# A linear-attention layer with its FFN on one core: the loop over heads written out, and the squares of o moved behind the first level of a slot

## Chip, core and metric

The kernel runs on one core of one Trainium2 chip. The metric is the device time of one execution in microseconds. Engines are named as in the profile: PE is TensorE, DVE VectorE, ACT ScalarE, POOL GpSimd, SP SyncE.

## What is computed

The reference is one transformer block on x of 4 sequences x 512 positions x 256 features in fp32. Its attention part has 16 heads of width 128:

```python
q = short_conv(h @ Wq, cq); k = short_conv(h @ Wk, ck)      # 4 taps, then silu
v = short_conv(h @ Wv, cv); w = l2norm(short_conv(h @ Ww, cv))
g = log_sigmoid(h @ Wf1 @ Wf2); beta = sigmoid(h @ Wb)
# per head, over t: two gated states
Sk = Sk * exp(g)[None, :] + k[:, None] * (beta * w)[None, :]
Sv = Sv * exp(g)[:, None] + (beta * w)[:, None] * v[None, :]
o  = softmax(q @ Sk * scale) @ Sv
o  = o * rsqrt(mean(o * o) + eps) * norm_w * sigmoid(h @ Wg1 @ Wg2 + bg2)
x  = layernorm(x + o_all_heads @ Wo)
x  = layernorm(x + down(silu(gate(x)) * up(x)))   # int8 weights, 1024 wide
```

## The kernel before

Work is cut into 64 **units**: one unit is one head (16) with one sequence (4) of 512 positions, held as four chunks of 128. The scan over time is done as a tree of 9 levels: products of decays over blocks of 1, 2, 4, ... positions, the last two levels across chunks.

The units run through a software pipeline. A **slot** n works on up to four units at once: `u1` is unit n (projections, convolutions, silu, forget gate), `u2` is unit n-1 (keys against queries, the scores by levels into `V_ps`), `u3` is unit n-2 (softmax, the way back through the levels with `W` and `mix_ps`, then o), `u4` is unit n-3 (normalisation, gate, output projection, sum into `acc`). There are 67 slots, 0 to 66; from 3 to 63 all four units are at work.

Each engine has its own program, written by hand as a sequence per slot, and the engines meet only through semaphores that count up. `Unit.count(per, k)` gives the count that an earlier step of this unit has reached. `slots(eng, heads, seqs)` (L53 to 62) yields slots 0 to 3 written out (`head is None`, counts are Python numbers), then `eng.Fori(1, heads)` with four slots in its body (the counts are computed from the loop's register on the engine's sequencer and waited for with a register), then slots 64 to 66 written out. So a turn of the loop is a head: slots 4 to 7, 8 to 11, and so on to 60 to 63. All four compute engines have this loop (PE, DVE, ACT, POOL). SP has a loop of its own that loads each head's weights.

In written-out slots `s.edge` is true, and PE first waits for some sixteen counts that say that all earlier slots are finished (L1199 on).

The order inside a slot that the change touches:

- **DVE**: the negative row maximum of the scores of u3 (L1055, `mx`), the first DVE instruction of a slot; then for levels 2 to 6 of u2 a product of decays (L519, `tot`), a copy (L458, `U`) and two products (L466, `wT`), and `U_top` (L453); then three convolution steps each for two branches (L473), the nine levels with `V_ps` (L548 to L560), the masked copies into A2 (L587), the conversions of values, four additions to `acc` (L540), and at the end the copies and products of levels 0 and 1 of u1 (again L458, L466). In the first slot of a head L1049 copies the head's filter coefficients before L1055.
- **ACT**: in the first slot of a head the high part of three weight matrices (L902, `w_hi`); tanh of the output gate of u4 (L911, `tg`); four exponentials (L365), each with an accumulator read; taps (L346) and copies out of PSUM; for r in 0 to 8 the work beside the levels; last o out of PSUM (L973, `oN`), V (L978), tanh and plus one (L355, L359) of u1, and the four squares of o of u3 with their sums (L985). The squares' elements are written to `unused_chunk(c)`, a part of A that no one reads; only the sums `ssqo` are used.
- **POOL**: `w_lo` (L815, first slot of a head, after `w_hi`); four small instructions of 128x4 elements that make the scale of o of u4 from its sums, the softmax's sums Z and an exponent of -0.5 (L823 to L830, `rms`); seven pairs of a product into W (L311, after PE's `mix_ps`) and a product into A_lev (L840); then the silu products of q and k of u1 (L499, L503, `qk`; L503 is a pair).
- **PE**: projection of v for u2, projection of w for u1 (both L594; the second waits for `tg`, which frees its PSUM bank, and for `w_lo`), transposes of the exponentials (L708), keys against queries (L702), the first mix products (L669, L681), the forget-gate projection (L1246), then level by level.

Of the kernel before, what the change touches and what calls it, by code (L numbers as in the profile page):

```python
# [10 lines left out]
ALU = mybir.AluOpType  # L11
ACT = mybir.ActivationFunctionType
AX_X = mybir.AxisListType.X

P = 128
# [22 lines left out]
class Slot:  # L38


    def __init__(self, head, off, units):
        def unit(lag):
            if head is None and not 0 <= off - lag < units:
                return None
            return Unit(head, off - lag)

        self.u1, self.u2, self.u3, self.u4 = (unit(lag) for lag in range(4))
        self.edge = head is None
        self.n = off
        self.j = off % 4  # L50


def slots(eng, heads, seqs):  # L53

    units = heads * seqs
    for n in range(seqs):
        yield Slot(None, n, units)
    with eng.Fori(1, heads) as h:
        for j in range(seqs):
            yield Slot(h, j, units)  # L60
    for n in range(units, units + 3):
        yield Slot(None, n, units)


def wait(eng, sem, value):

    if not isinstance(value, int) or value > 0:
        eng.wait_ge(sem, value)


def build(nc, x, Wq, Wk, Wv, Ww, cq, ck, cv, Wf1, Wf2, Wb, Wg1, Wg2, bg2, norm_w, Wo,
# [14 lines left out]
    with ExitStack() as ctx:  # L86
        def sb(name, shape, dt=F32):
            return stacks[-1].enter_context(nc.sbuf_tensor(name, shape, dt))
# [77 lines left out]
        A2 = sb("A2", [P, C, P])  # L166
        oN = sb("oN", [P, T])

        ssqo = sb("ssqo", [P, 2, C])
        rms = sb("rms", [P, 2, C])  # L170
        tg = sb("tg", [P, T])
# [206 lines left out]
        def evac_UT(act, u2, i):  # L378

            act.wait_ge(UT_ps_ready, u2.count(6, i + 1))  # L380
            if i == 0:
                wait(act, KV_ps_ready, u2.count(1, 0))
                dst, src = UT_top[:, 0:2, :], tr_ps[:, 0:2 * P].rearrange("p (c m) -> p c m", c=2)
            elif i == 1:
                dst, src = UT_top[:, 2:5, :], tr_ps[:, 0:3 * P].rearrange("p (c m) -> p c m", c=3)
            else:
                wait(act, V_ps_ready, u2.count(9, (0, 0, 4, 6)[i - 2]))
                n = T // 2 * len(UT_LEVELS[i - 2])
                dst, src = UT[:, i % 2, 0:n], tr_ps[:, 0:n]
            nc.scalar.activation(dst, src, ACT.Copy).then_inc(UT_done, 1)  # L390
# [388 lines left out]
        def _(pool):  # L779
# [27 lines left out]
            pool.wait_ge(mask_ready, 3 + 8 * IN_CHUNK)  # L807
            pool.wait_ge(const_ready, 4)

            for s in slots(pool, H, B):  # L810
                u1, u2, u3, u4 = s.u1, s.u2, s.u3, s.u4
                if u1 and s.j == 0:

                    pool.wait_ge(high_done, 2 * u1.h + 1)
                    nc.gpsimd.tensor_tensor(w_lo[:, 0:3], w_raw[:, 0:3], w_hi[:, 0:3].bitcast(F32), ALU.subtract)\  # L815
                        .then_inc(low_done, 1)
                if u4:

                    r = rms[:, u4.par % 2, :]
                    z = Z[:, u4.par, :]  # L820
                    wait(pool, acc_done, u4.count(4, -4))
                    pool.wait_ge(a_done, u4.count(4, 4))
                    nc.gpsimd.tensor_tensor(r, z, z, ALU.mult).then_inc(rms_step, 1)  # L823
                    pool.wait_ge(rms_step, u4.count(4, 1))
                    nc.gpsimd.tensor_tensor(r, r, consts[:, 2, :], ALU.mult).then_inc(rms_step, 1)
                    pool.wait_ge(rms_step, u4.count(4, 2))
                    pool.wait_ge(osq_done, u4.count(4, 4))
                    nc.gpsimd.tensor_tensor(r, r, ssqo[:, u4.par % 2, :], ALU.add).then_inc(rms_step, 1)
                    pool.wait_ge(rms_step, u4.count(4, 3))
                    nc.gpsimd.tensor_tensor(r, r, consts[:, 1, :], ALU.pow).then_inc(rms_step, 1)  # L830
                for i in range(IN_CHUNK):
                    lev = IN_CHUNK - 1 - i
                    if u3:
                        grow_W(pool, u3, i)
                    if u2:
                        if i == 0:
                            wait(pool, V_ps_ready, u2.count(9, 0))
                            pool.wait_ge(A_done, u2.count(4, 4))
                        dst = A_lev[:, lev].rearrange("p c (n l) -> p c n l", l=1 << lev)
                        nc.gpsimd.tensor_tensor(dst, diag_after_odd(lev), mask_cols(lev), ALU.mult)\  # L840
                            .then_inc(Alev_done, 1)
                if u3:
                    grow_W_ends(pool, u3)
                if u1 and s.j == 0:
                    pool.wait_ge(high_done, 2 * u1.h + 2)
                    nc.gpsimd.tensor_tensor(w_lo[:, 3], w_raw[:, 3], w_hi[:, 3].bitcast(F32), ALU.subtract)\
                        .then_inc(low_done, 1)
                if u1:

                    f = fac[:, u1.par, :]  # L850
                    pool.wait_ge(wN_step, u1.count(4, 4))
                    nc.gpsimd.tensor_tensor(f, ssq[:, u1.par % 2, :], consts[:, 0, :], ALU.add).then_inc(fac_step, 1)
                    pool.wait_ge(fac_step, u1.count(3, 1))
                    nc.gpsimd.tensor_tensor(f, f, consts[:, 1, :], ALU.pow).then_inc(fac_step, 1)
                    silu_qk(pool, u1, 1)
                    pool.wait_ge(fac_step, u1.count(3, 2))
                    if s.n == 0 and s.edge:
                        pool.wait_ge(beta_step, 2 + NT)
                    bt = beta[:, u1.par * C:(u1.par + 1) * C, bass.ds(u1.h, 1)].rearrange("p c o -> p (c o)")
                    nc.gpsimd.tensor_tensor(f, f, bt, ALU.mult).then_inc(fac_step, 1)  # L860
                    silu_qk(pool, u1, 2)
# [15 lines left out]
        def _(act):  # L877
# [15 lines left out]
            act.wait_ge(small_in, 16 * 5)  # L893
            nc.scalar.activation(bg2_sb[:, :], bg2_sb[:, :], ACT.Copy, scale=0.5).then_inc(gbias_set, 1)

            for s in slots(act, H, B):
                u1, u2, u3, u4 = s.u1, s.u2, s.u3, s.u4
                if u1 and s.j == 0:

# [39 lines left out]
                for r in range(LEVELS):  # L939
                    if u2 and r in (0, 2, 4, 5):  # L940
                        evac_UT(act, u2, (2, 2, 3, 3, 4, 5)[r])
                    if u1 and r == 1:
                        tap(act, u1, 1)
                    if u1 and r == 3:
# [33 lines left out]
                    nc.scalar.activation(V[:, :], V_ps[:, :], ACT.Copy).then_inc(V_done, 1)  # L978
                if u1:
                    tanh(act, u1, 2)  # L980
                if u3:

                    act.wait_ge(oN_done, u3.count(1, 1))
                    for c in range(C):
                        nc.scalar.activation(unused_chunk(c), oN[:, c * P:(c + 1) * P], ACT.Square,  # L985
                                             accum_out=ssqo[:, u3.par % 2, c:c + 1]).then_inc(osq_done, 1)

            act.wait_ge(ffn["q_in"], 48)
            for i, dst in enumerate((wg_r, wu_r, wd_r)):
# [29 lines left out]
        def _(dve):  # L1019
# [20 lines left out]
            dve.wait_ge(mask_ready, 3 + 8 * IN_CHUNK)  # L1040
            dve.wait_ge(const_ready, 4)

            for s in slots(dve, H, B):
                u1, u2, u3, u4 = s.u1, s.u2, s.u3, s.u4
                if u1 and s.j == 0:

# [118 lines left out]
        def _(pe):  # L1165
# [33 lines left out]
            last.then_inc(first_ps, 1)  # L1199
            pe.wait_ge(beta_step, 2)  # L1200

            for s in slots(pe, H, B):
                u1, u2, u3, u4 = s.u1, s.u2, s.u3, s.u4
                if s.edge:

# [177 lines left out]
```

## Time and profile before

| | us |
|---|---|
| median of 3 runs | 2337.76 (2333.8 to 2338.34) |
| profiled execution | 2341.29 |
| its span in the trace | 2339.6 |
| PE busy | 2040.0 (87%), 12192 matmuls |
| DVE busy | 1966.1 (84%), 4955 instructions |
| ACT busy | 1208.3 (52%), 3359 |
| POOL busy | 1114.0 (48%), 1741 |

The span is the time from the first to the last instruction of one profiled execution. Busy time is the union of an engine's instructions; register arithmetic, branches and waits of the sequencer are not in it. A slot starts, for the reader of the trace, at L1055: slot 3 at 130.42 us, slot 4 at 163.18, slot 8 at 294.29, slot 64 at 2115.91. From there on the last units and the FFN follow.

### The profile page before, as it was taken

To read this page: it belongs to the slowest core of one execution; us is meant where nothing else is said; L and a number is where in the kernel's file an instruction comes from. 1 tells how busy PE (TensorE), PEld (TensorE's weight loads), DVE (VectorE), ACT (ScalarE), POOL (GpSimd) and SP (SyncE) were. 2 spreads that over 40 slices of the span, in tenths; PEclk is the share of its full clock that TensorE was granted. 3 is DMA by queue.
4 is the path that set the end of the run, shared out by engine and by line. 5 is a ranking of instruction groups with operands and counts; after the bars stand their busy time and mean duration, and the time that the engine had idled before them with its cause. 6 is when DMAs were issued, how large, how long until landed. Compare 5 with 4: busy or idle time off the path is not lost.

```text
span 2339.6 us, 48157 instructions
## 1 busy us (share of the span) xinstructions
PE 2040.0 (87%) x12192; PEld 1652.6 (71%) x12192; DVE 1966.1 (84%) x4955; ACT 1208.3 (52%) x3359; POOL 1114.0 (48%) x1741
## 2 busy tenths in 40 slices
PE   7789899898989899898989899898989898997576
PEld 6577777677777777677777777677777677776465
DVE  1899889898989899898989899898989898995555
ACT  2455555555555556554555555555555555553322
POOL 4355545455444554445545454445545454544233
PEclk7899999999999999999999999999999999998688
DMA  2000000000000000000000000000000000000000
GB/s 56 1 11 5 10 4 10 7 6 11 5 12 5 10 4 13 5 8 10 5 12 5 12 5 9 5 10 7 5 13 5 12 5 10 4 5 1 16 18 18
DMA packets 41834, 21.82 MB, mean 9 GB/s; under 512 B 13744, under 2 KB 41520, under 8 KB 41520
## 3 DMA queue, kind: packets, MB, share of 16 engines
q1 hardware_dynamic: 41520, 18.10, 2.9%
q8 instruction: 141, 2.31, 0.4%
q14 instruction: 173, 1.42, 0.2%
HBM read 15.99 MB, written 2.10 MB: 8 GB/s over the span
## 4 chain that ended last, share of the span: by engine, by line
DVE 44%; issue 24%; PE 23%; POOL 3%; ACT 2%; DVEq 2%; DMA 1%; SPq 0%; POOLq 0%; ACTq 0%
DVE conv L473 12%; DVE U L458 5%; PE proj_ps L594 5%; DVE A L587 5%; DVE wT L466 4%; DVE tot L519 3%; DVE wT L483 3%; PE proj_ps L1246 3%; DVE V_ps L560 3%; DVE acc L540 2%; PE work_ps L708 2%; PE V_ps L649 2%; PE V_ps L627 2%; PE mix_ps L681 2%; ACT conv L346 2%
## 5 line engine op out<-in xcount | busy, mean ns | idle before, releaser
L473 DVE SCALAR_TENSOR_TENSOR conv<-proj_ps,coef,conv 128x511 f32<-128x511 f32 (+2 forms) x576 | 422.4, 733 | 64.1 <-ACT conv L346 59.5
L311 POOL TENSOR_TENSOR W<-W,tot 128x256 f32<-128x256 f32 x384 | 256.1, 667 | 368.7 <-PE mix_ps L681 363.1
L840 POOL TENSOR_TENSOR A_lev<-A,masks 128x256 f32<-128x256 f32 x448 | 332.9, 744 | 162.0 <-ACT A L375 162.0
L594 PE MATMUL proj_ps<-hT_hi,w_hi 128*128 128x512 f32 x512 | 238.5, 466 | 108.7 <-issue 47.7
L681 PE MATMUL mix_ps<-W,U 128*128 128x128 f32 x1792 | 309.4, 294 | 13.0 <-POOL W L311 6.3
L649 PE MATMUL V_ps<-A_lev,UT 128*128 128x128 f32 x1792 | 288.7, 284 | 31.7 <-DVE V_ps L560 31.6
L681 PEld LDWEIGHTS mix_ps<-W,U 128*128 128x128 f32 x1792 | 250.7, 191 | 59.9 <-POOL W L311 40.5
L649 PEld LDWEIGHTS V_ps<-A_lev,UT 128*128 128x128 f32 x1792 | 240.0, 191 | 61.0 <-issue 52.1
L587 DVE COPY_PREDICATED A<-masks,mix_ps 128x256 f32<-128x256 uint32 x448 | 269.1, 601 | 6.6 <-PE mix_ps L681 6.6
L390 ACT ACTIVATE UT<-tr_ps 128x512 f32<-128x512 f32 (+1 forms) x256 | 139.3, 544 | 172.8 <-PE tr_ps L618 170.7
L466 DVE TENSOR_TENSOR wT<-wT,tot 128x128 f32<-128x128 f32 x768 | 208.0, 313 | 14.8
L594 PE MATMUL proj_ps<-hT_lo,w_hi 128*128 128x512 f32 x512 | 213.2, 416 | 0.0
L594 PE MATMUL proj_ps<-hT_hi,w_lo 128*128 128x512 f32 x512 | 213.1, 416 | 0.0
L560 DVE TENSOR_TENSOR V_ps<-V_ps,tot 128x256 f32<-128x256 f32 x384 | 168.6, 439 | 52.7 <-PE V_ps L649 52.5
L594 PEld LDWEIGHTS proj_ps<-hT_hi,w_hi 128*128 128x128 f32 x512 | 102.7, 201 | 154.4 <-issue 132.0
L346 ACT ACTIVATE conv<-proj_ps,coef 128x512 f32<-128x512 f32 x192 | 131.2, 683 | 138.9 <-PE proj_ps L594 138.9
L503 POOL TENSOR_TENSOR qk<-th,conv 128x256 f32<-128x256 f32 x128 | 91.0, 732 | 234.1 <-ACT th L359 234.1
L375 ACT ACTIVATE A<-work_ps,fac 128x512 f32<-128x512 f32 (+3 forms) x256 | 128.2, 530 | 125.9 <-PE work_ps L702 125.7
L702 PE MATMUL work_ps<-qk 128*128 128x512 f32 (+3 forms) x512 | 178.2, 450 | 0.9 <-ACT A L375 0.9
L355 ACT ACTIVATE th<-conv 128x512 f32<-128x512 f32 x256 | 161.9, 632 | 26.6 <-DVE conv L473 24.7
L311 POOL TENSOR_TENSOR W<-W,gT 128x256 f32<-128x256 f32 x64 | 54.1, 845 | 236.0 <-PE mix_ps L681 236.0
L458 DVE COPY U<-wT 128x256 f32<-128x256 f32 x448 | 161.2, 360 | 2.3
(181 smaller groups left out, 4868.3 us busy)
## 6 DMA issues: line engine op xcount, KB each, us to landing
acc<-in_L_attn_hidden_states SPq DMA_DIRECT2D x1, 2048.0 KB, 8.4
w_raw<-in_L_attn_Ww SPq DMA_DIRECT2D x16, 128.0 KB, 3.0
w_raw<-in_L_attn_Wq SPq DMA_DIRECT2D x16, 128.0 KB, 2.2
w_raw<-in_L_attn_Wk SPq DMA_DIRECT2D x16, 128.0 KB, 2.3
w_raw<-in_L_attn_Wv SPq DMA_DIRECT2D x16, 128.0 KB, 2.1
wo_raw<-in_L_attn_Wo SPq DMA_DIRECT2D x16, 128.0 KB, 2.0
out_x<-acc SPq DMA_DIRECT2D x4, 512.0 KB, 2.9
wf_head<-in_L_attn_Wf SPq DMA_DIRECT2D x16, 64.0 KB, 1.9
```

The costliest lines, as they stand in the source:

```text
L311: nc.gpsimd.tensor_tensor(w, w, block_tot(u3.par, lev, 0), ALU.mult).then_inc(W_step, 1)
L346: nc.scalar.activation(conv[:, CONV_BUF[i], :], proj_ps[:, CONV_BANK[i], :], ACT.Copy, scale=filt(i, KW - 1)).then_inc(tap_done, 1)
L458: nc.vector.tensor_copy(Ulev(u, lev).rearrange("p (n e l) -> p n e l", e=2, l=L), merged(X, lev))\
L466: nc.vector.tensor_tensor(x_, x_, odd_tot(u.par, lev, e), ALU.mult).then_inc(U_step, 1)
L473: nc.vector.scalar_tensor_tensor(y_, proj_ps[:, CONV_BANK[i], 0:T - back], filt(i, KW - 1 - back), y_, ALU.mult, ALU.add).then_inc(conv_st ...
L560: nc.vector.tensor_tensor(v, v, block_tot(u2.par, lev, 0), ALU.mult).then_inc(V_step, 1)
L587: nc.vector.copy_predicated(dst, mask_cols(lev).bitcast(U32), mix_cols(lev % 2, lev)).then_inc(mix_done, 1)
L594: last = nc.tensor.matmul(dst, w[:, k, :], x_(k), start=(k == 0 and n == 0), stop=(k == KT - 1 and n == 2))
L649: last = nc.tensor.matmul(dst, UT[:, i % 2, at:at + P], A_lev[:, lev, 2 * p:2 * p + 2, :], start=False, stop=True, skip_group_check=True)
L681: last = nc.tensor.matmul(mix_ps[:, half, p * P:(p + 1) * P], Ulev(u3, lev)[:, p * P:(p + 1) * P], after_odd(W[:, p * T // 2:(p + 1) * T / ...
L702: nc.tensor.matmul(work_ps[:, A_BANK[c], c * P:T], qk[:, 1, c * P:(c + 1) * P], qk[:, 0, c * P:T], start=True, stop=True).then_inc(A_ps_re ...
L840: nc.gpsimd.tensor_tensor(dst, diag_after_odd(lev), mask_cols(lev), ALU.mult)\
```

## The change

The loop over heads is gone from the four compute engines. `slots` yields all 67 slots written out, with constant counts; SP keeps its loop. `s.edge`, which turns on PE's extra waits, is now true for slots 0 to 3 and 64 to 66 only, the same slots as before.

ACT's squares of o move from the end of the slot (unit u3) to the next slot (the same unit, now u4), behind the copy of `UT` at r = 0; their elements go to a new buffer `squares`, and the place of the sums follows the unit. POOL's four `rms` instructions move within their slot from its start to behind the third pair of W and A_lev (i = 2).

```diff
-        self.edge = head is None
+        self.edge = head is None and not 3 < off < units

-def slots(eng, heads, seqs):
-    units = heads * seqs
-    for n in range(seqs):
-        yield Slot(None, n, units)
-    with eng.Fori(1, heads) as h:
-        for j in range(seqs):
-            yield Slot(h, j, units)
-    for n in range(units, units + 3):
-        yield Slot(None, n, units)
+def slots(heads, seqs):
+    for n in range(heads * seqs + 3):
+        yield Slot(None, n, heads * seqs)

+        squares = sb("squares", [P, C, P])

 # POOL, in each slot
-                if u4:
-                    ... (wait acc_done, a_done; z*z; *consts; wait osq_done; +ssqo; pow)
                 for i in range(IN_CHUNK):
                     lev = IN_CHUNK - 1 - i
                     if u3:
                         grow_W(pool, u3, i)
                     if u2:
                         ... (A_lev)
+                    if u4 and i == 2:
+                        ... (the same four instructions and waits)

 # ACT, in each slot
                 for r in range(LEVELS):
                     if u2 and r in (0, 2, 4, 5):
                         evac_UT(act, u2, (2, 2, 3, 3, 4, 5)[r])
+                    if u4 and r == 0:
+                        act.wait_ge(oN_done, u4.count(1, 1))
+                        for c in range(C):
+                            nc.scalar.activation(squares[:, c, :], oN[:, c * P:(c + 1) * P], ACT.Square,
+                                                 accum_out=ssqo[:, u4.par % 2, c:c + 1]).then_inc(osq_done, 1)
 ...
                 if u1:
                     tanh(act, u1, 2)
-                if u3:
-                    act.wait_ge(oN_done, u3.count(1, 1))
-                    for c in range(C):
-                        nc.scalar.activation(unused_chunk(c), oN[:, c * P:(c + 1) * P], ACT.Square,
-                                             accum_out=ssqo[:, u3.par % 2, c:c + 1]).then_inc(osq_done, 1)

 # ACT, POOL, DVE, PE
-            for s in slots(eng, H, B):
+            for s in slots(H, B):
```

## Rows read from the trace of the kernel before

**Rows 1.** The page: busy time of the engines, and the chain that ended last.

```profile
PE 2040.0 (87%) x12192; PEld 1652.6 (71%) x12192; DVE 1966.1 (84%) x4955; ACT 1208.3 (52%) x3359; POOL 1114.0 (48%) x1741
...
DVE 44%; issue 24%; PE 23%; POOL 3%; ACT 2%; DVEq 2%; DMA 1%; SPq 0%; POOLq 0%; ACTq 0%
```

**Rows 2.** Busy time by stretch, slot 6. Columns: stretch, length, PE, PEld, DVE, ACT, POOL, PEclk, DMA, GB/s.

```profile
227.50:258.97 31.47, 28.76 (x180) 23.37 (x179) 28.89 (x74) 17.42 (x51) 15.62 (x25) 1.00 0.03 8
```

**Rows 3.** L58, the loop: PE's branch, count, ns min/median/max, first and last start.

```profile
L58 PEldq COMPARE_BRANCH  x15: 83/3544/3965, 289.9 to 2115.4; - x15
```

**Rows 4.** Waits: who waited for whom, us in total, times, longest us.

```profile
PE proj_ps L594 <- ACT tg L911: 46.6, 46, 1.2
...
DVE coef L1049 <- issue: 44.9, 15, 3.6
```

**Rows 5.** Timeline of DVE, starts of slots 3, 4, 6 to 9, 64: start us, us.

```profile
130.42 0.68 DVE L1055 TENSOR_REDUCE mx<-work_ps 128x4 f32<-128x512 f32 x1
...
163.18 0.69 DVE L1055 TENSOR_REDUCE mx<-work_ps 128x4 f32<-128x512 f32 x1
...
227.50 0.68 DVE L1055 TENSOR_REDUCE mx<-work_ps 128x4 f32<-128x512 f32 x1
...
258.97 0.69 DVE L1055 TENSOR_REDUCE mx<-work_ps 128x4 f32<-128x512 f32 x1
...
294.29 0.69 DVE L1055 TENSOR_REDUCE mx<-work_ps 128x4 f32<-128x512 f32 x1
...
326.84 0.69 DVE L1055 TENSOR_REDUCE mx<-work_ps 128x4 f32<-128x512 f32 x1
...
2115.91 0.69 DVE L1055 TENSOR_REDUCE mx<-work_ps 128x4 f32<-128x512 f32 x1
```

**Rows 6.** Timeline of DVE: growth of U in slot 3, ends of slots 3 and 5.

```profile
136.31 0.49 DVE L466 TENSOR_TENSOR wT<-wT,tot 128x128 f32<-128x128 f32 x2
...
161.74 0.28 DVE L458 COPY U<-wT 128x256 f32<-128x256 f32 x1
162.13 0.49 DVE L466 TENSOR_TENSOR wT<-wT,tot 128x128 f32<-128x128 f32 x2
...
226.76 0.29 DVE L458 COPY U<-wT 128x256 f32<-128x256 f32 x1
227.09 0.49 DVE L466 TENSOR_TENSOR wT<-wT,tot 128x128 f32<-128x128 f32 x2
```

**Rows 7.** Timelines of DVE and POOL around the starts of slots 7, 8 and 4.

```profile
260.23 0.83 DVE L458 COPY U<-wT 128x256 f32<-128x256 f32 x1
...
295.03 1.93 DVE L458 COPY U<-wT 128x256 f32<-128x256 f32 x1
...
259.48 1.42 POOL L503 TENSOR_TENSOR qk<-th,conv 128x256 f32<-128x256 f32 x2 [3.96 <-ACT th L359]
...
294.92 1.88 POOL L815 TENSOR_TENSOR w_lo<-w_raw,w_hi 128x768 fp32r<-128x768 f32 x1 [2.48 <-ACT w_hi L902]
...
162.71 1.42 POOL L503 TENSOR_TENSOR qk<-th,conv 128x256 f32<-128x256 f32 x2 [3.54 <-ACT th L359]
```

**Rows 8.** Timelines of ACT and POOL, slots 3 and 7; in brackets the idle before.

```profile
145.77 0.69 ACT L346 ACTIVATE conv<-proj_ps,coef 128x512 f32<-128x512 f32 x1 [2.23 <-PE proj_ps L594]
...
148.05 0.66 POOL L311 TENSOR_TENSOR W<-W,tot 128x256 f32<-128x256 f32 x1 [2.13 <-PE mix_ps L681]
...
260.86 0.26 POOL L823 TENSOR_TENSOR rms<-Z 128x4 f32<-128x4 f32 x1
...
261.82 1.01 POOL L830 TENSOR_TENSOR rms<-rms,consts 128x4 f32<-128x4 f32 x1
```

**Rows 9.** Timelines of DVE and POOL: first W product in slots 2 and 7.

```profile
101.49 0.68 DVE L1055 TENSOR_REDUCE mx<-work_ps 128x4 f32<-128x512 f32 x1
...
107.32 0.84 POOL L311 TENSOR_TENSOR W<-W,gT 128x256 f32<-128x256 f32 x1 [5.91 <-PE mix_ps L681]
...
266.43 0.85 POOL L311 TENSOR_TENSOR W<-W,gT 128x256 f32<-128x256 f32 x1 [3.60 <-PE mix_ps L681]
```

More of the change, by code:

```diff
@@ L808, in _ @@
             pool.wait_ge(const_ready, 4)
-            for s in slots(pool, H, B):
+            for s in slots(H, B):
                 u1, u2, u3, u4 = s.u1, s.u2, s.u3, s.u4
@@ L816, in _ @@
                         .then_inc(low_done, 1)
-                if u4:
[L819 to L830, printed above, removed]
                 for i in range(IN_CHUNK):
@@ L841, in _ @@
                             .then_inc(Alev_done, 1)
+                    if u4 and i == 2:
+                        r = rms[:, u4.par % 2, :]
+                        z = Z[:, u4.par, :]
+                        wait(pool, acc_done, u4.count(4, -4))
+                        pool.wait_ge(a_done, u4.count(4, 4))
+                        nc.gpsimd.tensor_tensor(r, z, z, ALU.mult).then_inc(rms_step, 1)
+                        pool.wait_ge(rms_step, u4.count(4, 1))
+                        nc.gpsimd.tensor_tensor(r, r, consts[:, 2, :], ALU.mult).then_inc(rms_step, 1)
+                        pool.wait_ge(rms_step, u4.count(4, 2))
+                        pool.wait_ge(osq_done, u4.count(4, 4))
+                        nc.gpsimd.tensor_tensor(r, r, ssqo[:, u4.par % 2, :], ALU.add).then_inc(rms_step, 1)
+                        pool.wait_ge(rms_step, u4.count(4, 3))
+                        nc.gpsimd.tensor_tensor(r, r, consts[:, 1, :], ALU.pow).then_inc(rms_step, 1)
                 if u3:
@@ L894, in _ @@
             nc.scalar.activation(bg2_sb[:, :], bg2_sb[:, :], ACT.Copy, scale=0.5).then_inc(gbias_set, 1)
-            for s in slots(act, H, B):
+            for s in slots(H, B):
                 u1, u2, u3, u4 = s.u1, s.u2, s.u3, s.u4
@@ L1041, in _ @@
             dve.wait_ge(const_ready, 4)
-            for s in slots(dve, H, B):
+            for s in slots(H, B):
                 u1, u2, u3, u4 = s.u1, s.u2, s.u3, s.u4
@@ L1200, in _ @@
             pe.wait_ge(beta_step, 2)
-            for s in slots(pe, H, B):
+            for s in slots(H, B):
                 u1, u2, u3, u4 = s.u1, s.u2, s.u3, s.u4
```

## Prediction

> **What bounds the kernel now.** I read the page first. VectorE (DVE) and TensorE (PE) are both busy over 80% of the span, and the chain that ended last is 44% DVE and 24% "issue" [rows 1]. A share over the span hides stages, so I cut the span by one instruction that every slot has once on DVE: the row maximum of L1055, the first DVE work of a slot. In an ordinary looped slot of 31.47 us DVE is busy 28.89 us, ACT 17.42, POOL 15.62 [rows 2]. DVE's own order carries the slot; ACT and POOL have room.
>
> Then the slot lengths, from one L1055 to the next [rows 5]. Third slot of a turn of the loop: 258.97 - 227.50 = 31.47 us. Fourth, which has the jump back at its end: 294.29 - 258.97 = 35.32. First slot of the next turn: 326.84 - 294.29 = 32.55. Sixty slots, from 163.18 to 2115.91, take 1952.73 us, 32.55 each. So a turn pays twice: 3.8 us at the jump (other turns somewhat less) and about 1.1 in its first slot. The first is explained by PE's compare-and-branch of L58, 83 ns at its shortest and 3544 ns in the median of 15 [rows 3]; DVE loses 44.9 us before L1049 in 15 "issue" waits, 3.0 each [rows 4].
>
> The second I take to be a collision. In slot 8 the DVE copy at 295.03 takes 1.93 us and ends 0.16 after POOL's 1.88 us subtraction w_lo (L815, 294.92 to 296.80). In slot 7 the same copy (260.23, 0.83 us) ends at 261.06, 0.16 after POOL's pair of products qk (L503), 259.48 to 260.90 [rows 7]. Undisturbed this copy takes 0.29 [rows 6]. So a DVE instruction that works in SBUF and starts beside a large POOL instruction ends when that one does.
>
> **The loop written out.** It removes the jump and the sequencer's arithmetic for the counts. PE's extra waits of the edge slots are kept out of slots 4 to 63. What is a written-out slot worth? The kernel before has a full one, slot 3 (all four units at work). Its last DVE work, L466 at 162.13, ends at 162.62; in the looped slot 5 the L1055 behind it starts 0.08 before that end (227.09 + 0.49 = 227.58 against 227.50) [rows 5, 6]. So without the loop's entry slot 3 would be 162.54 - 130.42 = 32.12 us long, which is 0.65 longer than 31.47. The constants are no gift. One place where it is seen: from the copy L458 to the product L466 it is 162.13 - 161.74 = 0.39 us written out and 227.09 - 226.76 = 0.33 looped [rows 6]; other self-waits of DVE lie the same way. I take slot 3 as the model since it comes from the same lines with the same constant waits, though PE's edge waits stand in it.
>
> Slot 3 also shows something that is not yet in its own length. POOL's qk pair behind it starts at 162.71, 0.17 after the point where the next L1055 would be, against 259.48 - 258.97 = 0.51 in the loop [rows 5, 7]: DVE ends its slot later, POOL does not. The pair takes 1.42 us, so the blocked copy then ends 0.17 + 1.42 + 0.16 = 1.75 after L1055, not 2.09: 0.34 less in every slot. A written-out slot in the middle: 32.12 - 0.34 = 31.78 us.
>
> First slot of a head: w_lo (1.88 us) now follows straight behind the qk pair (nothing stops POOL at the jump), from about 1.6 to 3.5 after L1055, and holds the next DVE product until 3.6 where it would end at 1.75 + 0.05 + 0.29 = 2.1. That is +1.5 us, once a head; in the loop the stall at the jump had let the qk pair pass while DVE stood. The small copy L1049 (0.17 us) shifts L1055 into time that DVE waits anyway.
>
> Sum over the sixty slots: 15 x (4 x 31.78 + 1.5) = 1929.3, against 1952.7: -23.4 us. Slot 3 itself, 163.18 - 130.42 = 32.76 with the loop's entry, becomes 32.12: -0.6. Together -24.0.
>
> **Squares of o.** They leave the end of a slot (L985, behind tanh) for the place behind the first level. What they free: tanh of the gate can follow at once, and PE stood 46.6 us for it in 46 cases over the span, 1.0 each [rows 4]. But that PE work is early in a slot, and its next meeting with DVE is the projection of the forget gate (L1246), for which PE waits on DVE's convolution in any case; with no such wait the 1.0 us would count in full. So I count 0 for it. Where they go: ACT idles 2.23 us before L346 at 145.77 in slot 3, waiting for PE [rows 8]; four squares with read-outs take under 1.3 us there. Hidden; without that hole 1.3 us on the way to the convolution. The new buffer costs no time.
>
> **rms on POOL,** moved behind the third pair of level products. The four small steps last from 260.86 to 261.82 + 1.01 = 262.83, 1.97 us, and the hole before the fourth W product is 2.13 us (148.05) [rows 8]. It fits with 0.1 to spare; waiting for osq_done is covered, since the squares end over a microsecond earlier. Queued behind it are W and A_lev, for which PE and then DVE wait; the excess I bound between 0 and 1.97 us a slot (no cover at all), and take 0. The result is read by DVE near the end of the slot. In the last slot the new order may add about 1 us of tail, bounds -1 to +3; I take 0.
>
> A rule bears on the wait ahead of L311. The Trainium skill ("SBUF — State Buffer", Who interferes with whom) says that VectorE and GpSimd arbitrate for a shared pair of ports under an exclusive lock and whoever issues first blocks the other for a whole instruction, and names two-input VectorE work, copies and tensor_scalar as able to contend. The ends 0.16 us after POOL's in rows 7 agree for the first two; no row shows tensor_scalar. By the rule without exception the first rival below is what happens, since U_top (L453, tensor_scalar) stands right behind L466.
>
> **Rivals.**
> (a) *Earlier W meets DVE's growth of U.* With the squares gone, ACT starts its exponentials as soon as the maximum is there, as in slot 2, which has no gate; there POOL's W product (L311) starts at 107.32, 5.83 us after L1055 at 101.49 [rows 9], where slot 7 has it at 266.43, 7.46 after. The last growth products stand at 136.31 - 130.42 = 5.89 and about 6.10 in slot 3, ending 6.38 [rows 6]; less 0.34 they start at 5.55 and 5.76. So POOL comes 0.07 behind the start of the last one: free by a hair. Should it come before (or should U_top behind it block too), DVE loses POOL's 0.84 + 0.16 less the 0.3 that it would have taken, about 0.7 us, in the 45 slots that are not first of a head (there w_lo delays W as well). +31.5 - 24 = +7.5: 2349 in the profile, 2345 as a median. It decides from L311 starting under 5.8 us after L1055. For it: the margin. Against it: U_top has one SBUF input.
> (b) *Constant waits cost nothing,* slot 3's surplus being PE's edge waits and the start of the kernel. A slot then is 31.47, and 15 x (4 x 31.47 + 1.5) = 1910.7: -42, 2296. Against it: the surplus builds up on DVE step by step.
> (c) *The qk pair keeps its 0.51.* Slots of 32.12: 15 x (128.5 + 1.5) = 1950, -3: 2335, no change.
> (d) *The change does not do what it says:* a long straight program stalls on loading its code, as the jump does. The loop's middle slots cross as much code without a stall, 31.47 each, so I give it little; at one PE stall of 3.5 us per head nothing of the gain is left.
>
> **How the numbers follow.** The profiled execution is 2341.3 us (span 2339.6), 3.5 above the median of 2337.8. -24.0 on the median is 2313.8; I say 2314. Forecast 0.55 (own range 2304 to 2322), (a) 0.20, (b) 0.10, (c) 0.10, (d) and the rest 0.05. A measurement of this kernel can tell about 0.2%, 4.7 us, from no change. Faster: forecast, (b) and a part of (c), 0.68. Slower: most of (a) and (d), 0.18. Same: 0.14. The range takes in (a) and (c) and a part of (b): 2296 to 2346.
>
> **What would show it.** No branch and no 3 us "issue" on any engine from slot 4 to 63; clock without a dip each fourth slot. Slots of 31.8, first slots of a head 33.3, with w_lo ending 0.15 before a DVE product of some 1.8 us. L466 0.39 to 0.40 behind L458 everywhere. POOL's qk pair 0.15 to 0.2 behind L1055, L311 near 5.85, the fourth W product not later against L1055 than 17.3. The forecast is wrong if slots are under 31.5 (then (b)), or if one of the last growth instructions lasts 0.9 us or more, (a).

## The result: 2.6% slower, where 1% faster was forecast

The changed kernel takes 2398.26 us (median of 4, 2393.94 to 2399.33), the kernel before 2336.47 beside it (4, 2333.80 to 2338.34): ratio 1.0262, 95% interval 1.0244 to 1.0280. The time lies outside the range. The profiled execution took 2393.94 us with a span of 2392.2. Executions over 1.5% above the fastest of the same kernel count as slow and enter no ratio; of the kernels below only e11 has such executions, three of its four.

Line numbers are those of the kernel named. In the changed kernel DVE's row maximum, the start of a slot, is L1050, and other lines too stand a little higher than before. A *stand* is one unbroken piece of idle time of PE; a *half-clock stretch* is a stretch in which the granted clock is 1.2 GHz instead of 2.4.

### The profile after

The page of the changed kernel: busy time of the engines, and the chain by engine.

```profile
PE 2060.1 (86%) x12192; PEld 1665.2 (70%) x12192; DVE 1975.0 (83%) x4955; ACT 1217.4 (51%) x3359; POOL 1119.2 (47%) x1741
...
DVE 54%; PE 24%; issue 14%; POOL 3%; ACT 3%; DVEq 1%; DMA 1%; SPq 0%; POOLq 0%; ACTq 0%
```

Against [rows 1] "issue" fell from 24 to 14% of the chain. The jump is gone: DVE has no "issue" wait before its copy of the coefficients any more (44.9 us before, [rows 4]), and PE's longest before a projection at L589 is 0.4 us. That accounts for only a part of the ten points; the rest was not traced. And PE is busy 20 us longer with the same 12192 instructions. An engine that does the same work in more busy time has been slowed, and that points at its clock.

Busy time by stretch in the changed kernel: slots 9 and 10, then slot 9 cut in three. Columns as in [rows 2]; the eighth is the granted clock.

```profile
327.48:361.38 33.90, 30.27 (x181) 24.50 (x180) 28.37 (x74) 17.71 (x51) 15.79 (x25) 0.95 0.00 1
361.38:393.65 32.27, 28.62 (x181) 23.14 (x180) 29.14 (x74) 17.75 (x52) 15.78 (x25) 1.00 0.03 8
327.48:337.70 10.22, 7.74 (x38) 5.02 (x37) 9.53 (x29) 6.45 (x18) 2.34 (x3) 1.00 0.00 1
337.70:341.20 3.50, 3.50 (x15) 3.12 (x14) 1.89 (x5) 1.86 (x4) 0.63 (x1) 0.51 0.00 0
341.20:361.38 20.18, 19.03 (x132) 16.36 (x131) 16.95 (x42) 9.40 (x29) 12.82 (x21) 1.00 0.00 1
```

Slot 9 is 1.63 us longer than its neighbour and has a stretch at the lower level of the clock (0.51 of 2.4 GHz, so 1.2); slot 10 has none. The clock samples of the trace give 39 such stretches in slots 4 to 63, together 136.5 us; the kernel before has 15 (78.5 us), all at the jump or in a first slot. The new ones, 3.4 us each as a rule, begin 8.6 to 10.5 us after L1050, in 34 of the 45 slots that are not first of a head. Those 34 take 34.07 us on average, the 11 without 32.31, and the 15 first slots 33.25: together 2012.6 against 1952.7.

What comes just ahead of the stretch? PE's timeline in slot 9 after, at the forget-gate projection (L1241); in brackets the idle time before.

```profile
332.98 0.81 PE L697 MATMUL work_ps<-qk 128*128 128x384 f32 x2
334.45 0.30 PE L613 MATMUL tr_ps<-ident,U_top 128*128 128x128 f32 x1 [0.66 <-DVE U_top L448]
334.59 0.27 PE L613 MATMUL tr_ps<-ident,wT 128*128 128x128 f32 x1
336.68 1.10 PE L1241 MATMUL proj_ps<-f1T,wf_head 128*128 128x512 f32 x2 [1.82 <-DVE conv L468]
337.61 0.45 PE L697 MATMUL work_ps<-qk 128*128 128x128 f32 x2
337.85 0.84 PE L613 MATMUL tr_ps<-ident,wT 128*128 128x128 f32 x3
```

The same place in the same slot of the kernel before.

```profile
333.64 0.81 PE L702 MATMUL work_ps<-qk 128*128 128x384 f32 x2
334.29 0.27 PE L618 MATMUL tr_ps<-ident,U_top 128*128 128x128 f32 x1
334.40 0.27 PE L618 MATMUL tr_ps<-ident,wT 128*128 128x128 f32 x1
335.42 1.12 PE L1246 MATMUL proj_ps<-f1T,wf_head 128*128 128x512 f32 x2 [0.75 <-DVE conv L473]
336.38 0.39 PE L702 MATMUL work_ps<-qk 128*128 128x128 f32 x2
336.60 0.49 PE L618 MATMUL tr_ps<-ident,wT 128*128 128x128 f32 x3
```

PE now stands 0.66 + 1.82 us within three microseconds where it stood 0.75, and the three transposes behind the projection take 0.84 us instead of 0.49. Over the span, waits of the changed kernel (total, times, longest):

```profile
PE proj_ps L1241 <- DVE conv L468: 96.9, 58, 1.8
...
PE tr_ps L613 <- DVE U_top L448: 30.7, 46, 1.2
...
DVE V_ps L548 <- PE V_ps L622: 73.7, 54, 2.7
```

And their counterparts in the kernel before, beside the 46.6 us for tg of [rows 4], which no longer exist:

```profile
PE proj_ps L1246 <- DVE conv L473: 40.4, 56, 1.9
...
DVE V_ps L553 <- PE V_ps L627: 22.9, 54, 2.0
```

PE was handed its 1.0 us per slot early, as the forecast said, and spends it waiting for DVE's convolution, as the forecast also said. Then DVE waits 50 us more for PE, whose work around and behind the projection runs at half clock. In e3 below, where the stretches are gone, the same wait is 26.7 us.

The second row, U_top, is another matter. POOL, then DVE, in slot 10 after:

```profile
367.23 0.93 POOL L306 TENSOR_TENSOR W<-W,gT 128x256 f32<-128x256 f32 x1 [4.21 <-PE mix_ps L676]
```

```profile
366.98 0.49 DVE L461 TENSOR_TENSOR wT<-wT,tot 128x128 f32<-128x128 f32 x2
367.50 0.74 DVE L448 TENSOR_SCALAR U_top<-wT,tot 128x128 f32<-128x128 f32 x1
368.17 2.30 DVE L468 SCALAR_TENSOR_TENSOR conv<-proj_ps,coef_v,conv 128x511 f32<-128x511 f32 x3
```

The W product of [rows 9] starts 5.85 us after L1050, where 5.83 was expected. It leaves the growth products alone and hits the tensor_scalar behind them: U_top ends 0.08 us after the product does. It lasts over 0.6 us in 44 of 64 slots after, in none before (0.29 each).

### The profile page after: what moved, and what is told of

The parts are those of the page before. It is cut to its first block, busy times and chain, and to the rows that moved or that the text cites. A ratio compares the mean times of both kernels' runs of the same rounds, so it can differ in the third digit from the quotient of the medians.

```text
span 2392.2 us, 41372 instructions
## 1 busy us (share of the span) xinstructions
PE 2060.1 (86%) x12192; PEld 1665.2 (70%) x12192; DVE 1975.0 (83%) x4955; ACT 1217.4 (51%) x3359; POOL 1119.2 (47%) x1741
## 4 chain that ended last, share of the span: by engine, by line
DVE 54%; PE 24%; issue 14%; POOL 3%; ACT 3%; DVEq 1%; DMA 1%; SPq 0%; POOLq 0%; ACTq 0%
DVE conv L468 14%; DVE wT L461 7%; PE proj_ps L589 6%; DVE A L582 6%; DVE U L453 6%; DVE acc L535 4%; PE proj_ps L1241 3%; PE V_ps L622 3%; DVE V_ps L555 3%; DVE wT L478 3%; PE mix_ps L676 3%; DVE vT L487 2%; DVE tot L514 2%; PE tr_ps L613 2%; ACT conv L341 2%
## 5 line engine op out<-in xcount | busy, mean ns | idle before, releaser
L306 POOL TENSOR_TENSOR W<-W,tot 128x256 f32<-128x256 f32 x384 | 261.0, 680 | 297.3 <-PE mix_ps L676 290.4
L676 PEld LDWEIGHTS mix_ps<-W,U 128*128 128x128 f32 x1792 | 258.6, 196 | 87.8 <-issue 70.7
L589 PE MATMUL proj_ps<-hT_hi,w_hi 128*128 128x512 f32 x512 | 227.6, 445 | 46.0 <-POOL w_lo L810 36.5
L461 DVE TENSOR_TENSOR wT<-wT,tot 128x128 f32<-128x128 f32 x768 | 213.4, 319 | 41.3 <-DVE U L453 1.4
L589 PE MATMUL proj_ps<-hT_lo,w_hi 128*128 128x512 f32 x512 | 205.9, 402 | 0.0
L589 PE MATMUL proj_ps<-hT_hi,w_lo 128*128 128x512 f32 x512 | 205.9, 402 | 0.0
L697 PE MATMUL work_ps<-qk 128*128 128x512 f32 (+3 forms) x512 | 184.2, 464 | 0.4 <-ACT A L370 0.4
L1241 PE MATMUL proj_ps<-f1T,wf_head 128*128 128x512 f32 x128 | 87.3, 770 | 96.9 <-DVE conv L468 96.9
L453 DVE COPY U<-wT 128x256 f32<-128x256 f32 x448 | 166.5, 372 | 0.0
```

What stands on the lines that cost most here:

```text
L306: nc.gpsimd.tensor_tensor(w, w, block_tot(u3.par, lev, 0), ALU.mult).then_inc(W_step, 1)
L453: nc.vector.tensor_copy(Ulev(u, lev).rearrange("p (n e l) -> p n e l", e=2, l=L), merged(X, lev))\
L461: nc.vector.tensor_tensor(x_, x_, odd_tot(u.par, lev, e), ALU.mult).then_inc(U_step, 1)
L589: last = nc.tensor.matmul(dst, w[:, k, :], x_(k), start=(k == 0 and n == 0), stop=(k == KT - 1 and n == 2))
L676: last = nc.tensor.matmul(mix_ps[:, half, p * P:(p + 1) * P], Ulev(u3, lev)[:, p * P:(p + 1) * P], after_odd(W[:, p * T // 2:(p + 1) * T / ...
L697: nc.tensor.matmul(work_ps[:, A_BANK[c], c * P:T], qk[:, 1, c * P:(c + 1) * P], qk[:, 0, c * P:T], start=True, stop=True).then_inc(A_ps_re ...
```

## Experiments

The ratios are against runs of the kernel before on the same chip; each kernel ran on one of several chips. "Other slots" are the second to fourth slots of a head; "stretches" are those at half clock in slots 4 to 63; the last column is the mean stand of PE ahead of the forget-gate projection, in second, third and fourth slots (one number where they agree). Slot lengths are means of the profiled execution.

| kernel | us (median) | ratio, 95% | first slots | other slots | stretches | stand at L1241 |
|---|---|---|---|---|---|---|
| before | 2336.47 | 1 | 32.75 | 32.48 | 15 | 0.75, 0.74, 0.50 |
| changed | 2398.26 | 1.0244 to 1.0280 | 33.25 | 33.64 | 39 | 1.82 |
| e1_unroll_only | 2328.38 | 0.9954 to 0.9979 | 33.91 | 31.83 | 13 | 1.10, 1.11, 0.87 |
| e2_loop_squares | 2410.47 | 1.0258 to 1.0346 | 33.93 | 33.71 | 40 | 1.78, 1.79, 1.67 |
| e3_after_filler | 2339.22 | 1.0002 to 1.0022 | 33.31 | 32.37 | 11 | 0.27, 0.29, 0.29 |
| e4_unroll_rms | 2330.11 | 0.9959 to 0.9984 | 34.05 | 31.83 | 14 | 1.10, 1.11, 0.87 |
| e5_wait_order | 2289.65 | 0.9759 to 0.9847 | 33.21 | 31.21 | 5 | 0.65, 0.66, 0.41 |
| e6_early_low | 2255.98 | 0.9641 to 0.9673 | 30.38 | 31.53 | 0 | 0.65, 0.66, 0.41 |
| e7_after_tap_first | 2358.58 | 1.0079 to 1.0139 | 33.25 | 32.59 | 21 | 1.82, 1.81, 1.80 |
| e8_loop_squares_filler | 2366.79 | 1.0118 to 1.0152 | 33.88 | 32.74 | 15 | 0.26, 0.26, 0.15 |
| e9_half_filler | 2345.35 | 1.0027 to 1.0053 | 33.27 | 32.50 | 12 | 1.05 |
| e10_tap_filler | 2324.70 | 0.9934 to 0.9967 | 33.33 | 31.97 | 9 | 0.29, 0.29, 0.27 |
| e11_squares_on_best | 2326.98 | | 30.33 | 33.09 | 30 | 1.72, 1.73, 1.58 |
| e12_best_filler | 2273.66 | 0.9715 to 0.9753 | 30.56 | 31.89 | 0 | 0.20, 0.20, 0.06 |

### The parts of the change alone

**e1_unroll_only**: the changed kernel with squares (below) and rms back at their old places.

```diff
-                    if u4 and r == 0:
-
-                        act.wait_ge(oN_done, u4.count(1, 1))
...
+                if u3:
+
+                    act.wait_ge(oN_done, u3.count(1, 1))
```

> The loop written out alone; squares of o and rms stay where they were before. Theory A (the squares' move lets TensorE run ahead, it then stands 1.8 us before the forget-gate projection, and its clock is halved for 3.4 us in most slots): here the idle time before that projection stays near 0.7 us, no half-clock stretch in slots 5 to 63, slots of 31.8 us, 33.3 for the first of a head, in all about 24 us under before: 2313. Theory B (the straight program itself costs: constant waits, loading code): slots of 33 us and more as in the changed kernel, about 2390. No dips but slots of 32.1 would mean that the qk pair did not move against DVE: 2335.

It gained 8 us. The other slots are 31.83 on average, most of them 31.75 to 31.92, where the sum had 31.78: the model from slot 3 holds. What is missing is in the first slots, 33.91 instead of 33.28, and 13 of these 15 have a half-clock stretch 4 us after L1050, in the stretch where PE waits for w_lo. 15 x 0.63 = 9.5 us, and 45 x 0.05 = 2.3: together the 11.9 by which 60 slots (1941.2) miss the sum of 1929.3. The profiled executions differ by 15.2 us, the medians by 8 only: e1's profiled one is 2 us under its median, the one of before 5 over the 2336.5. The rest of what is missing to 24 lies in that.

**e2_loop_squares**: the loop kept, only squares and rms moved.

> The loop is kept; squares and rms are moved as in the changed kernel. Theory A: TensorE idles 1.3 to 1.8 us before the forget-gate projection, half-clock stretches appear in the middle slots of a head as well, slots of 32 to 33.5 instead of 31.4, in all 30 to 60 us over before: 2365 to 2395. Theory B: the squares are hidden, within 5 us of before.

Even slower than the whole change, with 40 stretches, 25 of them in second and third slots. Ten of its 15 second slots have one (33.44 us; 31.82 without), and all 15 third slots (33.68). With e4 below, the harm comes with the squares' place, looped or not (with rms moved too in both). The fourth slots stood 1.67 us too, with nothing ahead of it for U_top, and none of the 15 has a stretch there; theirs are at the jump.

**e4_unroll_rms**: e1 with rms alone at its new place.

> The loop written out and rms on GpSimd moved, the squares at the end of a slot as before. Theory A: the same as the loop written out alone, within 4 us (about 2313), since rms fits into a hole of GpSimd. If the new place of rms delays the fourth W product and what hangs on it, it is slower than the loop written out alone by up to 60 x 2 us.

No difference from e1 (other slots 31.83 in both). The step of the forecast that counted 0 for rms stands, and the squares, or the squares together with rms, are left as the cause.

### Is it the stand that halves the clock?

**e3_after_filler**: the changed kernel with work for PE in its stand, in the other slots.

```diff
+                if u1 and u2 and u3 and s.j:
+                    wait(pe, mix_done, u3.count(7, -1))
+                    for _ in range(14):
+                        nc.tensor.transpose(mix_ps[:, 1, 0:P], ident[:, :], ident[:, :])
                 if u1:
```

> The changed kernel with 14 idle transposes of the identity (their output is not used) on TensorE in front of the forget-gate projection, in all slots but the first of a head, some 1.5 us of the 1.8 us in which it stood. Theory A: no half-clock stretch in those slots, all of them near 32.3 us as the undisturbed ones of the changed kernel, in all 2396 - 60 = 2338. Theory B, or if the clock is only a companion of the delay: no gain, or slower by what the extra work takes.

PE's timeline in slot 10 of this kernel:

```profile
368.03 0.30 PE L613 MATMUL tr_ps<-ident,U_top 128*128 128x128 f32 x1 [0.66 <-DVE U_top L448]
368.17 0.27 PE L613 MATMUL tr_ps<-ident,wT 128*128 128x128 f32 x1
368.27 1.69 PE L1240 MATMUL mix_ps<-ident 128*128 128x128 f32 x14
370.25 1.10 PE L1245 MATMUL proj_ps<-f1T,wf_head 128*128 128x512 f32 x2 [0.29 <-DVE conv L468]
371.19 0.38 PE L697 MATMUL work_ps<-qk 128*128 128x128 f32 x2
371.41 0.49 PE L613 MATMUL tr_ps<-ident,wT 128*128 128x128 f32 x3
```

Fourteen transposes that compute nothing take 59 us off the kernel. The projection itself starts no earlier against L1050 (9.20 us in slot 9 after, 9.20 here), so the filler let no other work start earlier; what changed is that PE is busy in its stand, and the clock behind it. DVE's wait of 73.7 us for V_ps fell to 26.7. Stretches in the other slots go from 34 to 1. The 0.66 us ahead of U_top's transpose is still there, and so is the longer slot: 32.34 where there is no stretch.

**e9_half_filler**: 7 transposes instead of 14, which leaves 1.05 us of the stand.

> The changed kernel with 7 idle transposes instead of 14 ahead of the forget-gate projection, so that about 1.05 us of the stand of 1.82 us is left, as in the kernel with only the loop written out (1.10 us, no low stretch in slots 1 to 3). Theory A (the length of the stand decides): no or hardly any low stretches in slots 1 to 3, slots 32.3, total 2338 to 2345. Rival (all that TensorE idled ahead of it counts too, U_top's .5 us included): low stretches in some of these slots, 2350 to 2380.

Four of 45 other slots have a stretch, against 34 with the full stand and 1 with 0.29 us. 2345 us, at the top of what was expected of the stand's length. The rival isn't out: e1's stands of 1.1 us in 30 slots, without U_top's 0.66 ahead of them, gave none.

**e8_loop_squares_filler**: e2 with the same 14 transposes.

> The kernel before with its loop kept, squares and rms moved as in the change, and 14 idle transposes of TensorE ahead of the forget-gate projection in slots 1 to 3 of a head. Without them this kernel took 2410. Theory A (the stand before the projection halves the clock whatever the loop's form): the low stretches of slots 1 and 2 go, slots about 31.9, slot 3 with the loop's branch 33.0, total 2345 to 2360. Rival: the clock falls because of the loop or of the squares' place as such: low stretches stay, 2400 to 2425 (the idle transposes cost time only).

2411 fell to 2367: no stretch in the second and third slots, which are 31.83 and 31.99 us, as expected. The total is 7 above the expectation, because I had put 33.0 for the fourth slot: its jump makes it 34.38, and in the kernel before it is 34.67. Against the kernel before, the second and third slots stay 0.55 and 0.51 us longer; U_top is over 0.6 us in 31 slots here. The first slots are 1.13 us longer than before (33.88 against 32.75), 14 of 15 with a stretch: over half of the 31 us by which this kernel is slower than before. Why is open.

### The meeting with U_top

**e7_after_tap_first**: the changed kernel with ScalarE's tap put ahead of its copy of W, so that POOL's W product comes later.

```diff
+                if u1:
+                    tap(act, u1, 0)
...
-                if u1:
-                    tap(act, u1, 0)
```

> The changed kernel with ScalarE's first copy out of PSUM (the tap of the u1 tile) put ahead of its copy of W (L915). W comes out of ScalarE about .57 us later, so POOL's W product L311 falls behind the growth of U on DVE (L453 .. U_top) instead of into it. Theory A (two causes: TensorE's stand of 1.82 us before the forget-gate projection halves the clock; apart from it the W product meets U_top on DVE for .5 us): the stand shrinks to some 1.25 us since the projection's input is converted off a tap that is earlier, so few or no low stretches in slots 1 to 3 of a head, slots at 31.8, total 2315 to 2335. Theory B (only the meeting of W and U_top goes, the stand stays): slots 33.5 less .4, total about 2375 to 2385. Theory C (the order of ScalarE's two copies is neutral): 2398.

POOL, then DVE, in slot 9 of this kernel, where L1050 starts at 325.25:

```profile
331.39 0.92 POOL L306 TENSOR_TENSOR W<-W,gT 128x256 f32<-128x256 f32 x1 [4.56 <-PE mix_ps L676]
```

```profile
331.32 0.29 DVE L448 TENSOR_SCALAR U_top<-wT,tot 128x128 f32<-128x128 f32 x1
331.53 2.31 DVE L468 SCALAR_TENSOR_TENSOR conv<-proj_ps,coef_v,conv 128x511 f32<-128x511 f32 x3
```

The product starts 0.07 us behind U_top and U_top keeps its 0.29. It is long in 13 slots instead of 44, and a slot without a stretch and without a long U_top is 31.8 to 31.9 us in most cases, against 32.3. So the meeting costs 0.5 us a slot. Theory A's second half was wrong: the stand did not shrink to 1.25, it is 1.82 as before. Yet only 15 other slots have a stretch instead of 34, and slot by slot the trace says which: PE still stands 0.59 us or more for U_top in 13 of the 45, and 10 of these 13 have a stretch; of the 32 that have only the stand of 1.8 us, 5 do. The stand alone is rarely followed by half clock; with the one for U_top just ahead of it, it mostly is. So the meeting seems to cost twice, 0.5 us on DVE and a part in the clock. It isn't proof: nine of the ten are third slots of a head, where 1 of 5 others has a stretch; in second slots it is 0 of 2 against 4 of 13. 2359 lies between what the theories said; the four executions scatter from 2347 to 2366, and the profiled one is the fastest, so that the 15 may be more in others.

**e10_tap_filler**: both repairs.

> The changed kernel with both repairs: ScalarE's tap ahead of its copy of W (2359 alone) and 14 idle transposes of TensorE in its stand before the forget-gate projection (2339 alone). Theory A (the forecast's sum of 2314 was spoilt by two things and no more, the W product that meets U_top and the halved clock): slots 1 to 3 of a head 31.8, first slot 33.15, 60 slots 15 x (3 x 31.8 + 33.15) = 1928, total 2314 to 2320. Rival (a third cost of the squares' place is left, or the two repairs overlap): 2330 to 2340.

2324.7: 0.5% under the kernel before, no stretch in the other slots, most of them 31.8 to 31.9. It lies 5 us over the 2314 to 2320; U_top is still long in 10 slots, nine of them among the 45, which take 32.5 to 32.8, and 9 first slots have a stretch. The two causes do account for the loss of the change: e1, which leaves the squares alone, takes 2328.4.

### Waits and first slots: what is worth doing instead

**e5_wait_order**: e1 with the wait that ends last named first at seven places, so that the instruction carries that one and the others stand ahead of it as instructions of their own.

```diff
+            dve.wait_ge(U_step, u.count(22, 3 * lev + 1))
...
-            dve.wait_ge(U_step, u.count(22, 3 * lev + 1))
```

> The loop written out, squares as before (2328), with the wait that ends last named first at seven places (growth of U, growth of W, mix products, W's product, the tap, the forget-gate projection, the first level's scores), so that it is carried by the instruction itself and the waits that ended long ago stand as separate instructions ahead of it, done while the engine would wait anyway. Theory A: each of some 12 hand-overs on a slot's path loses 30 to 50 ns: slots 31.3 instead of 31.8, total 2298 to 2306. Rival: constant waits cost the same in either order: 2328. Rival on the other side: TensorE's stand of 1.1 us before the projection grows past where the clock falls, since everything ahead of it is shorter: over 2340.

Forty us for the order of lines, with executions from 2277 to 2296, all below e1's lowest of 2325. The growth of U, in slot 10 of e1 and then in slot 9 of e5 (timelines of DVE):

```profile
361.09 0.30 DVE L453 COPY U<-wT 128x256 f32<-128x256 f32 x1
361.49 0.49 DVE L461 TENSOR_TENSOR wT<-wT,tot 128x128 f32<-128x128 f32 x2
```

```profile
321.61 0.29 DVE L453 COPY U<-wT 128x256 f32<-128x256 f32 x1
321.93 0.50 DVE L461 TENSOR_TENSOR wT<-wT,tot 128x128 f32<-128x128 f32 x2
```

0.40 becomes 0.32: the price of the written-out form in [rows 6] was that of the order of waits, not of constants. The trace has the separate wait instruction (21 ns, L458 in both): in e1 it is the wait for U's last step and runs at 361.43, behind the copy, with the product 0.06 us after it; in e5 it is the wait for the decays and runs at 321.62, while the copy is under way. Other slots 31.83 to 31.21, first slots 33.91 to 33.21: 45 x 0.62 + 15 x 0.70 = 38.4 us. The rival with a growing stand was wrong, it is 0.65 now. A part of the first slots' gain is the clock: 5 of them have a stretch instead of 13.

**e6_early_low**: e5 with the next head's w_hi and w_lo made in the last slot of the head before.

```diff
+                    if s.j == 3 and u1.h + 1 < H:
+                        pool.wait_ge(high_done, 2 * u1.h + 3)
+                        nc.gpsimd.tensor_tensor(w_lo[:, 0:3], w_raw[:, 0:3], w_hi[:, 0:3].bitcast(F32), ALU.subtract)\
+                            .then_inc(low_done, 1)
```

> e5_wait_order, and the next head's weight parts w_hi (ScalarE) and w_lo (POOL) made in the last slot of the head before, off the start of the first slot. Theory A: the first slot of a head loses the wait for w_lo (1.5 us) and the low stretch that goes with it (.6 us in 13 of 15): first slots 33.9 to about 32, 15 x 1.9 = 28 us less than e5_wait_order, total about 2272. Rival: the two operations push ScalarE and POOL late in slot 3, which then is 1 us longer: total 2290 or no gain.

The fastest kernel of the study, 3.4% below the one before. A head of four slots takes 124.97 us instead of 126.85, and there is no half-clock stretch left from slot 4 to 63. Better by 16 us than theory A had said, of which e5 had already brought 8 (2290 against 2298 to 2306). Its rival was half right: the fourth slot of a head is 1.0 us longer than in e5 (32.22 against 31.25), as it said, but the first is 2.8 us shorter.

**e11_squares_on_best**: e6 with squares and rms at the change's places.

> The change on top of the fastest kernel so far (2256): e6_early_low with squares and rms at the change's places, i.e. the changed kernel with the late waits named first and the next head's weight parts made early. Theory A (the squares' early place moves TensorE's wait for ScalarE's tg, 62 us in 61 times in e6_early_low, into a stand of some 1.7 us before the projection, and the W product comes into U_top's way): slots 31.2 to 31.6 without a low stretch, 33 to 33.3 with one, in about half of the slots 1 to 3, total 2275 to 2310. Rival (with everything ahead shorter the stand stays below what drops the clock): 2250 to 2262. Rival (the 62 us are gained): below 2235.

Three executions took 2326.96 to 2327.32 us at a clock of 0.953 to 0.954 and one took 2276.12 at 0.975: the same program runs one way or the other. The one is at the lower end of theory A's 2275 to 2310, the three are above it. What follows shows how an execution of the longer kind looks, and no more. In the profiled one (2327.32) every second and every third slot of a head has a stretch. Busy time of slot 9 and of its stretch, and then PE's timeline:

```profile
320.51:353.99 33.48, 30.29 (x181) 24.27 (x180) 29.32 (x75) 17.65 (x51) 15.67 (x25) 0.95 0.00 1
329.61:333.01 3.40, 3.36 (x9) 2.24 (x10) 2.24 (x4) 1.24 (x3) 0.37 (x1) 0.52 0.00 0
```

```profile
327.65 0.27 PE L613 MATMUL tr_ps<-ident,wT 128*128 128x128 f32 x1
329.65 2.02 PE L1251 MATMUL proj_ps<-f1T,wf_head 128*128 128x512 f32 x2 [1.72 <-DVE conv L468]
```

The stretch opens as the stand ends, and the two matmuls of the projection take 2.02 us instead of 1.10. The second and third slots, with 0.50 us for U_top and then 1.72, have a stretch 30 times in 30; the fourth, with 1.58 and nothing for U_top, none in 15.

**e12_best_filler**: e11 with the 14 transposes.

> e11_squares_on_best (2327 with a low stretch in every second and third slot of a head, 2276 in one execution) with the 14 idle transposes of TensorE ahead of the forget-gate projection. Theory A (the halved clock in those slots is all that the squares' place costs here): slots 1 and 2 at 31.2 to 31.4 instead of 33.46, total 2325.6 - 30 x 2.2 = 2256 to 2264, as with the squares at their old place (2256). Rival (with the clock safe the early squares gain at last what TensorE waited for tg, 62 us): below 2240. Rival (a second cost of the squares' place stays): 2270 to 2285.

No stretch, 2273.66 us: the third theory's number. Against the 2276.12 that e11 took once it is no clear difference, so e12 says little on the clock's cause. Against e6 it says more: theory A left out 18 us, and they are the meeting again. POOL, then DVE, in slot 9 of e12:

```profile
321.79 0.84 POOL L306 TENSOR_TENSOR W<-W,gT 128x256 f32<-128x256 f32 x1 [4.10 <-PE mix_ps L677]
```

```profile
321.83 0.88 DVE L448 TENSOR_SCALAR U_top<-wT,tot 128x128 f32<-128x128 f32 x1
```

In e6 the product starts at 322.78 in the same slot, 1.14 us behind U_top's start, and U_top takes 0.29. 0.88 - 0.29 = 0.59 us in 31 slots is 18.3 us; e12 - e6 is 17.7. With the clock safe, the squares' place gains nothing and costs about that meeting.

## Why the prediction was wrong

The failed step is in **Squares of o**: "with no such wait the 1.0 us would count in full. So I count 0 for it." The mechanism was seen (PE stood 1.0 us for tg, and would stand for the convolution in its place), but an idle PE was priced at nothing. It isn't free here: 0.88 + 0.75 us, 5.7 us apart, became 0.66 + 1.82, 0.3 us apart, and in 34 of 45 slots the clock fell to 1.2 GHz, from 0.8 us before the second one's end to 1.2 us after it. The stretches cost 59.8 us. A second term, the one of rival (a), was at nothing too: the W product that now meets U_top, 23.9 us. For the 60 slots:

| term | forecast | measured |
|---|---|---|
| other slots without a stretch (the meeting with U_top) | 45 x 31.78 | 45 x 32.31: +23.9 |
| first slots | 15 x 33.28 | 15 x 33.25: -0.5 |
| stretches at half clock behind the stand | 0 | 34 x 1.76: +59.8 |
| sum | 1929.3 | 2012.5 |

- **The loop written out** was right: no jump, no 3 us of "issue" on PE, other slots of 31.8 in e1. Alone it is worth 0.34%, 8 us; the sum had 24. The largest part of the difference, 9.5 us, lies in first slots, 13 of 15 of which have a half-clock stretch beside PE's wait for w_lo.
- **Constant waits** cost what slot 3 had shown, 0.39 to 0.40 us where the loop has 0.33. Over all such places of slots 4 to 63 the median is 0.40 in e1 and 0.33 in e5 and in the loop. But the reason given, that constants are no gift, was not the reason: e5 has constants and the 0.33. Rival (b) was wrong for this kernel and right for one with its waits in another order.
- **The qk pair** came 0.20 us behind L1050 in slot 10 (361.58 against 361.38), in the bounds given; rival (c) was wrong.
- **First slot of a head:** in slot 4 w_lo ends at 162.37 and DVE's product of 1.71 us at 162.52, as described. That the average of 33.25 meets the 33.28 is luck in part: 5 of the 15 have a half-clock stretch that the sum didn't have (33.4 to 33.5), and nine of the other ten are 33.1.
- **Rival (a)** was true in its clause "or should U_top behind it block too". It had 0.20. The margin had been worked out against the last growth product (0.07 us, and it held), and the tensor_scalar 0.3 us behind it was let off for having one SBUF input. The rule of the Trainium skill ("SBUF — State Buffer", Who interferes with whom), by which tensor_scalar may contend and the first to issue holds the ports for a whole instruction, agrees with most of what was measured: 0.74 to 0.90 us where POOL starts first, 0.29 where POOL starts 0.05 us later or more. But in e7 eight U_tops that start 0.02 to 0.04 us ahead of the product by the trace take 0.94 to 0.96 us all the same. The price was 0.53 a slot, 0.7 in the rival.
- **rms** at 0, and the squares in ACT's hole at 0: right (e4; slots of 31.79 in e7 are those of e1).
- **Rival (d)**, a straight program that stalls on its code, was wrong: nothing of the kind in slots 4 to 63.

The forecast looked for a clock dip only where there was one before, at the jump. It did not ask which edit would make a new one.

What stays open is what of the idle time counts. Stretches in the other slots, by PE's stand for U_top and the one ahead of the forget-gate projection:

| U_top, then projection | kernel | slots with a stretch |
|---|---|---|
| 0.59 to 1.18, then 1.82 | changed | 34 of 45 |
| 0.59 to 1.00, then 1.8 | e7 | 10 of 13 |
| 0.41, then 1.79 | e2 (second and third) | 25 of 30 |
| none, then 1.8 | e7 | 5 of 32 |
| none, then 1.67 | e2 (fourth) | 0 of 15 |
| 0.59 to 1.18, then 1.05 | e9 | 4 of 45 |
| 0.59 to 1.18, then 0.29 | e3 | 1 of 45 |
| none, then 1.1 | e1 (second and third) | 0 of 30 |

That the long stand is needed for nearly all of them is shown by e3 and e8, which fill it, and that the one ahead of it counts too is what e7's slots point to; no run changed it alone. Whether it is their sum or their nearness is not shown: e1 stands 2.06 us in all before the projection, as 0.95 and 1.1 far apart, the changed kernel 2.5. No run here explains which of like slots are hit, nor e11's two ways.

## What to carry to other kernels

When an edit lets an engine off a wait and the next wait takes the time over, add the two up before pricing it at nothing: for PE, more idle time close together can cost more than the waits themselves, here 1.76 us in each slot hit. A few idle transposes in such a stand tell at once whether the clock is the cause. And with several waits on one instruction, name the one that ends last first.

## What the runs showed of the hardware that was not expected

- Two stands of PE that fill 2.2 us or more of the 2.6 to 3.4 us ahead of a projection, the second 1.8 us long, came with 3.4 us at 1.2 GHz, as a rule, in 34 of 45 slots (changed), 25 of 30 (e2) and 10 of 13 (e7); the second alone, in 5 of 32 (e7). With 0.3 us or less left of it, in 1 of 45 (e3) and 0 of 45 (e10).
- One program, e11, took 2327 us three times and 2276 once, the clock 0.953 and 0.975.
- The order in which waits are named is worth 0.08 us at one hand-over and 0.6 us a slot, 1.7% of the kernel (e5 against e1).
- A tensor_scalar that starts 0.04 us behind a POOL product takes 0.88 us (e12); one that starts 0.07 us ahead takes 0.29, and one that starts 0.04 us ahead can still take 0.96 (e7).
